# Attention chain, one core: loops written out on every engine, and new orders in layer 1 and at the seams

**Trace summary.** The page is one execution under the profiler, slowest core; times in us unless marked ns, Lnnn a source line. Parts: engine busy times, 40 slices in busy tenths (PEclk is TensorE's granted clock), DMA queues, the critical chain, the costliest instruction groups (busy, mean ns, idle before and its releaser), DMA issues.

```text
span 3184.1 us, 41022 instructions
## 1 busy us (share of the span) xinstructions
PE 2961.9 (93%) x11316; PEld 2064.4 (65%) x11316; DVE 2318.2 (73%) x2654; ACT 2150.8 (68%) x3269; POOL 2311.7 (73%) x1617
## 2 busy tenths in 40 slices
PE   6999998999899999999989999899998999989998
PEld 4777765665577776566557777666656777756664
DVE  6888876666688886666668888666667888866664
ACT  3777776776477776677647777667755777767774
POOL 1888886667288898677728888867763888876666
PEclk9999999999999999999999999999999999999999
DMA  4777750000467775000056777400015777730000
GB/s 112 162 170 170 168 122 17 13 16 34 121 156 170 167 171 117 17 13 13 33 131 157 167 169 168 113 14 13 13 40 142 168 165 170 167 86 13 13 13 33
DMA packets 313903, 311.95 MB, mean 98 GB/s; under 512 B 36706, under 2 KB 299490, under 8 KB 313826
## 3 DMA queue, kind: packets, MB, share of 16 engines
q1 hardware_dynamic: 312576, 310.78, 40.8%
q10 hardware_dynamic: 1250, 0.23, 0.0%
HBM read 25.66 MB, written 8.39 MB: 11 GB/s over the span
## 4 chain that ended last, share of the span: by engine, by line
PE 35%; POOL 31%; issue 24%; DVE 3%; ACT 3%; SPq 2%; DMA 1%; POOLq 0%; ACTq 0%; DVEq 0%
POOL operands_r L1456 24%; PE bank_pair L761 13%; PE score_slot L684 12%; PE bank_pair L770 5%; SPq L530 2%; POOL work L1473 2%; DVE st L1137 2%; POOL operands_r L1530 1%; ACT work L883 1%; POOL x_stage L1476 1%; PE score_slot L599 1%; POOL x_residual L1481 1%; PE score_slot L723 1%; PE score_slot L731 1%; POOL weights_spread L1462 0%
## 5 line engine op out<-in xcount | busy, mean ns | idle before, releaser
L599 PE MATMUL score_slot<-operands_r 128*128 128x512 f32 x3072 | 794.4, 401 | 69.0 <-ACT work L872 59.6
L1456 POOL TENSOR_TENSOR operands_r<-acc,operands_r 128x1024 fp32r<-128x1024 f32 x256 | 608.3, 2396 | 298.1 <-ACT operands_r L895 297.7
L1137 DVE TENSOR_REDUCE st<-score_slot 128x1 f32<-128x1024 f32 x496 | 592.7, 1220 | 309.3 <-PE score_slot L684 304.4
L883 ACT ACTIVATE work<-score_slot,st 128x1024 f32<-128x1024 f32 x496 | 552.9, 1115 | 382.5 <-DVE st L1137 328.9
L1174 DVE TENSOR_REDUCE st<-score_slot 128x1 f32<-128x1024 f32 x496 | 595.2, 1210 | 209.2 <-PE score_slot L599 199.8
L1530 POOL TENSOR_TENSOR operands_r<-work,operands_r 128x1024 fp32r<-128x1024 f32 x256 | 604.3, 2378 | 191.6 <-ACT operands_r L967 191.6
L599 PEld LDWEIGHTS score_slot<-operands_r 128*128 128x128 f32 x3072 | 568.8, 190 | 245.5 <-ACT work L872 95.2
L872 ACT ACTIVATE work<-score_slot,st 128x1024 f32<-128x1024 f32 x512 | 568.0, 1110 | 186.1 <-DVE st L1174 161.5
L1456 POOL TENSOR_TENSOR operands_r<-work,operands_r 128x1024 fp32r<-128x1024 f32 x256 | 607.6, 2395 | 97.4 <-ACT operands_r L895 96.9
L1131 DVE STREAM_TRANSPOSE work<-work 128x1024 f32<-128x1024 f32 x512 | 619.4, 1228 | 14.9 <-ACT work L872 5.3
L684 PE MATMUL score_slot<-operands_r 128*128 128x512 f32 x1984 | 571.5, 422 | 20.2 <-ACT work L883 7.9
(11 more groups left out here) (158 smaller groups left out, 2652.9 us busy)
## 6 DMA issues: line engine op xcount, KB each, us to landing
acc<-work SPq DMA_DIRECT2D x1024, 128.0 KB, 2.3
work<-work SPq DMA_DIRECT2D x1024, 128.0 KB, 2.4
work<-in_x SPq DMA_DIRECT2D x16, 512.0 KB, 5.8
x_residual<-in_x SPq DMA_DIRECT2D x16, 512.0 KB, 5.3
x_stage<-in_x SPq DMA_DIRECT2D x32, 256.0 KB, 2.8
x_stage<-x_residual SPq DMA_DIRECT2D x32, 256.0 KB, 2.3
out<-x_residual SPq DMA_DIRECT2D x16, 512.0 KB, 3.5
wk_sb<-wk_t ACTq DMA_DIRECT2D x1, 64.0 KB
```

What stands on the lines that cost most here:

```text
L599: ins = mm(s[:, c * N:(c + 1) * N], a[:, t * P:(t + 1) * P], kk[:, q * QW + c * N:q * QW + (c + 1) * N], start=first, stop=last)
L883: act.activation(f[:, q, t, :], home.bank[:, :], ACT.Exp, bias=nm1[:, q, t:t + 1], accum_out=z1[:, q, t:t + 1]).then_inc(home.s_free, 1)
L1137: dve.tensor_reduce(nm1[:, q, t:t + 1], home.bank[:, :], AXX, ALU.max, negate=True).then_inc(s_max1, 1)
L1456: pool.tensor_tensor(in_blocks(ptl[i]), swapped_pair(n), in_blocks(pth[i].bitcast(F32)), ALU.subtract).then_inc(s_lod, 1)
```

**Old kernel.**

| | busy us | share of the span |
|---|---|---|
| TensorE matmuls (PE) | 2961.9 | 93% |
| TensorE weight loads (PEld, overlapping) | 2064.4 | 65% |
| VectorE (DVE) | 2318.2 | 73% |
| ScalarE (ACT) | 2150.8 | 68% |
| GpSimd (POOL) | 2311.7 | 73% |
| span of the profiled execution | 3184.1 | |
| the profiled execution's own time | 3185.9 | |
| median of three runs | 3188.33 | |

**Computes.**

```python
# layer 0 (per image; x is 128 x 4096)
xn = group_norm(x, 32 groups) * gamma + beta
q, k, v = wq @ xn + bq, wk @ xn + bk, wv @ xn + bv
weights = softmax(q.T @ k / sqrt(128), axis=-1)      # 4096 x 4096
x = x + wo @ (v @ weights.T) + bo
# layer 1 (theta, phi, g have 64 channels)
theta, phi, g = theta_w @ x + theta_b, phi_w @ x + phi_b, g_w @ x + g_b
attention = softmax(theta.T @ phi, axis=-1)          # 4096 x 4096
out = g @ attention
return x + W_w @ out + W_b
```

**Patch.** Every hardware loop (`Fori`) over batches, groups and iterations becomes a loop of the program that builds the kernel, on all five instruction streams, so that every instruction stands in the code once for each time that it runs. The counts that were worked out in registers become constants. Beside it, the orders of the tokens change in the merged stage (the fifth list of `PE_ORDER_0` and `ACT_ORDER_0`), in layer 1 (`PE_ORDER`, `ACT_ORDER`, `DVE_ORDER`, `POOL_ORDER`) and in the turn. The `batch` functions of ScalarE, VectorE and GpSimd change as TensorE's does.

```diff
--- before.py
+++ after.py
@@ -55,7 +55,7 @@
               "W2 B-2 S0 B-1 S1 B0 S2 S3 B1".split(),
               "B-2 S0 S1 B-1 S2 B0 S3 Q B1 Y B2".split(),
               "S0 S1 B-1 S2 W0 S3 B0 B1 W1".split(),
-              "F1 B-2 B-1 F2 B0 B1 W2 U4 B2 U5 B3 U6 U7".split())
+              "B-2 F1 F2 B-1 B0 B1 U4 U5 B2 B3 U6 W2 U7".split())
@@ -65,7 +65,7 @@
                "O2 J1 E0 J2 E1 E2 J3 E3 J4 J5".split(),
                "E0 J2 E1 E2 O2 J3 Q E3".split(),
                "J0 Y J1 X E0 E1 W0 J2 O2 E2 J3 E3 J4 J5".split(),
-               "J2 F1 F2 J3 O2 U4 O1 U5 U6 U7".split())
+               "F1 F2 J2 O2 J3 U4 O1 U5 U6 U7".split())
@@ -135,39 +135,43 @@
-PE_ORDER = ('SSPPSPSP', 'TPSSPPSSP', 'PSSPPSSP', 'PGSSPSSPP')
-ACT_ORDER = ('E0 H6 E1 E2 H7 E3'.split(),
+PE_ORDER = ('SSPPSSPP', 'TPSSPPSSP', 'PSSPPSSP', 'PGSSPSSPP')
+ACT_ORDER = ('E0 E1 H6 E2 H7 E3'.split(),
              'T0 H6 E0 E1 E2 E3 H7'.split(),
-             'E0 E1 H6 E2 E3'.split(),
-             'H3 E0 E1 D0 E2 E3 D1 H6 H7'.split())
+             'H6 E0 E1 E2 E3 H7'.split(),
+             'E0 E1 D0 E2 E3 D1 H6 H7'.split())
 DVE_ORDER = ('M0 M1 M2 M3'.split(),
-             'A0 T0 M0 M1 M2 B0 M3'.split(),
+             'A0 T0 M0 M1 M2 M3 B0'.split(),
              'M0 M1 A1 M2 M3'.split(),
-             'A2 G0 M0 M1 D0 M2 M3 R0 D1 W0 A3 R1 W1'.split())
+             'A2 G0 M0 M1 D0 M2 M3 R0 W0 D1 A3 R1 W1'.split())
 POOL_ORDER = ('G0 L2 L3'.split(),
-             'G0 L2 L3 L6'.split(),
-             'G0 L3'.split(),
-             'G0 L2 L3 T0 R0 R1'.split())
-PE_TURN = "P M P P P P E P P F K0 P G O0 K1 P P P O1 Q P P K2 P S0 P K3 O2 P S1 O3 V0 V1 S2 S3 V2 V3".split()
-ACT_TURN = "H H H R H K0 K1 H Q K2 H E0 K3 V0 E1 V1 E2 E3 V2 V3".split()
-DVE_TURN = "C T N F B A0 G A1 O0 K0 O1 K1 A2 Q K2 M0 R0 A3 K3 M1 O2 V0 R1 O3 M2 M3 V1 R2 R3 V2 V3".split()
-POOL_TURN = "G0 L L G1 L L L G2 L G3 L L".split()
+             'G0 L2 L3'.split(),
+             'L2 G0 L3'.split(),
+             'L2 G0 L3 R0 T0 R1'.split())
+PE_TURN = "P M P E P P P P O0 P F K0 P G O1 Q P P K1 K2 P P S0 K3 O2 P P P P S1 V0 O3 V1 S2 S3 V2 V3".split()
+ACT_TURN = "H H H R H H K0 Q K1 K2 H E0 K3 E1 V0 E2 V1 E3 V2 V3".split()
+DVE_TURN = "C T A0 N F B A1 G O0 K0 O1 Q K1 K2 A2 M0 O2 K3 A3 M1 R0 O3 V0 M2 R1 M3 R2 V1 V2 R3 V3".split()
+POOL_TURN = "G0 L L G1 L L L L L G2 G3 L".split()
 OF_LAST = "PAOHL"
 PROLOGUE = [(what[0].lower(), int(what[1:] or 0), 0 if what == "V1" else None)
...
@@ -542,7 +546,7 @@
                 sp.dma_start(xs[:, :], xr[:, 0:N]).then_inc(s_xs, 16)
                 sp.wait_ge(s_w1[1], b * NG + 1)
                 stats_chunk(slice(N, 2 * N))
-                with sp.Fori(0, NG - 2) as g:
+                for g in range(0, NG - 2):
                     gi = Groups(sp, b, g, NG)
                     sp.wait_ge(s_bs, gi(1, NG + 2))
                     sp.dma_start(xs[:, :], xr[:, bass.ds(g * N + N, N)]).then_inc(s_xs, 16)
@@ -555,22 +559,17 @@
             load_weights(sp, w[0::2])
             for c in range(NQ):
                 load_residual(None, 0, c)
-            with sp.Fori(0, B - 1) as b:
+            for b in range(B):
                 for q in range(NQ):
                     swap_blocks(b, 0, q, True)
-                with sp.Fori(1, NG) as g:
+                for g in range(1, NG):
                     for q in range(NQ):
                         swap_blocks(b, g, q, False)
-                x_chunks(b, b + 1)
-                end_of_batch(b, b + 1)
-                out_and_in(b, b + 1)
-            for q in range(NQ):
-                swap_blocks(B - 1, 0, q, True)
-            with sp.Fori(1, NG) as g:
-                for q in range(NQ):
-                    swap_blocks(B - 1, g, q, False)
-            x_chunks(B - 1, 0)
-            out_and_in(B - 1, None)
+                more = b < B - 1
+                x_chunks(b, (b + 1) % B)
+                if more:
+                    end_of_batch(b, b + 1)
+                out_and_in(b, b + 1 if more else None)
             for c in range(NQ):
                 sp.wait_ge(s_out[c], 16 * B)
@@ -849,18 +848,17 @@
             def batch(b, more):
                 group_0(b, 0, True, False)
-                with pe.Fori(1, NG - 1) as g:
+                for g in range(1, NG - 1):
                     group_0(b, g, False, False)
                 group_0(b, NG - 1, False, True)
                 iteration_1(b, -1, False)
-                with pe.Fori(0, NG - 1) as g:
+                for g in range(0, NG - 1):
                     iteration_1(b, g, True)
                 turn(b + 1, False, more)
-            with pe.Fori(0, B - 1) as b:
-                batch(b, True)
-            batch(B - 1, False)
+            for b in range(B):
+                batch(b, b < B - 1)
...
```

More of the change, by code:

```diff
@@ L1064, in batch @@
                 group_0(b, 0, True, False)
-                with act.Fori(1, NG - 1) as g:
+                for g in range(1, NG - 1):
                     group_0(b, g, False, False)
@@ L1069, in batch @@
                 iteration_1(b, -1, False)
-                with act.Fori(0, NG - 1) as g:
+                for g in range(0, NG - 1):
                     iteration_1(b, g, True)
                 turn(b + 1, False, more)
-            with act.Fori(0, B - 1) as b:
-                batch(b, True)
-            batch(B - 1, False)
+            for b in range(B):
+                batch(b, b < B - 1)
         @block.vector
@@ L1411, in batch @@
                 group_0(b, 0, True, False)
-                with dve.Fori(1, NG - 1) as g:
+                for g in range(1, NG - 1):
                     group_0(b, g, False, False)
@@ L1416, in batch @@
                 iteration_1(b, -1, False)
-                with dve.Fori(0, NG - 1) as g:
+                for g in range(0, NG - 1):
                     iteration_1(b, g, True)
                 turn(b + 1, False, more)
-            with dve.Fori(0, B - 1) as b:
-                batch(b, True)
-            batch(B - 1, False)
+            for b in range(B):
+                batch(b, b < B - 1)
         @block.gpsimd
@@ L1590, in batch @@
                 group_0(b, 0, True, False)
-                with pool.Fori(1, NG - 1) as g:
+                for g in range(1, NG - 1):
                     group_0(b, g, False, False)
@@ L1596, in batch @@
                 iteration_1(b, -1, False)
-                with pool.Fori(0, NG - 1) as g:
+                for g in range(0, NG - 1):
                     iteration_1(b, g, True)
                 turn(b + 1)
-            with pool.Fori(0, B - 1) as b:
-                batch(b, True)
-            batch(B - 1, False)
+            for b in range(B):
+                batch(b, b < B - 1)
 def kernel(**inputs):
```

**Estimate beforehand.** TensorE was taken to bound the kernel nearly everywhere. From 3188.3 us, 11 us for the jumps back and 8 us for new orders were taken off, giving 3169 us, between 3145 and 3188.

**After the run.** Run time went up by 0.8%.

The kernel after takes 3213.19 us in the median (3207.2 to 3215.82, four runs) against 3186.85 us before: the ratio is 1.008, with an interval of 1.0067 to 1.0093. The change makes the kernel 26.3 us slower. The profiled execution took 3215.82 us, with a span of 3214.1 us.

The account below looks back on a forecast made before the run.

Parts of the forecast that it names:

- two jumps back: Outer loop, after batches 0 and 1: VectorE stands 2.49 and 2.65 us; a jump costs about 5.5 us, both 11 us.
- new orders: Merged stage, turn and layer 1 iterations: may recover some 2 us per batch, 8 us over four batches.
- Straight-line code has to be fetched as it goes: Code written out in a row: no gap in the trace where it runs through, so nothing charged.
- The strongest way to a slower kernel: Merged stage and turn: TensorE waits longer for slot releases, 8 us per batch, ending at 3209 us; slower had chance 0.11.
- the steady iterations: Layer 1 iterations: TensorE busy 38.60 of 39 us, so new orders cannot shorten them by more than 0.4 us.

**Why the prediction was wrong.**

The forecast was 3169 us, by a gain of 11 us from two jumps back and 8 us from new orders, with nothing charged for code that runs straight on. The kernel took 3213.19 us.

**The main cause.** Writing out TensorE's loop over the groups of layer 0 makes its code stream in while SyncE issues the transfers that swap blocks of the scores, in series of 16. A 16 KB packet of that code that starts within a series holds it up, by 0.97 us in the mean of 39 cases, and TensorE then lacks the operands that come out of the swap. With that one loop put back in the finished kernel, the time fell from 3213.19 to 3184.07 us; with that one loop written out in the old kernel, it rose from 3187.6 to 3209.7 us. With the other four engines' loops over the groups put back instead, it stayed at 3209.74 us. These parts make up the loss of 26.3 us: 29.1 us for that loop and 6.5 us for the new orders, less 9.3 us for the two jumps back.

**The step that failed: "Straight-line code has to be fetched as it goes, but nothing that runs through in a row shows a gap in this trace, so I charge nothing."** It should have been charged 22 to 29 us, as the two runs on that loop measured. The trace of before did hold the price. Its packets of TensorE's code come where the code ran straight on there too, behind the seams of the batches. Twelve series of transfers with one such packet within them took 10.49 us in the mean from first to last issue, against 9.71 us without. The steps from one group to the next behind a seam took 51.2 us in the mean (eight steps with 11 packets), and those in the loop 49.9 us (twenty with one packet), though they differ in more than the packets. The mistake was to look for gaps marked "issue" on the engine whose code is fetched. TensorE does not stand still for its own code here. SyncE's transfers do, and the gap on TensorE is then booked to ScalarE or GpSimd, at the end of a chain of waits.

That TensorE is not starved by the fetch itself is seen in layer 1, where its code streams in as well but nothing is swapped. Timeline of VectorE, kernel after, the marks of two iterations:

```profile
621.60 0.42 DVE L1257 TENSOR_TENSOR setup_only<-score_slot,gbbe 128x256 f32<-128x256 f32 x1 [0.89 <-PE score_slot L730]
...
660.96 0.42 DVE L1257 TENSOR_TENSOR setup_only<-score_slot,gbbe 128x256 f32<-128x256 f32 x1 [0.89 <-PE score_slot L730]
```

The DMA queues of the same stretch:

```profile
q1 hardware_dynamic: 288, 0.52, 3.8%
q8 instruction: 1, 0.02, 0.1%
q14 instruction: 2, 0.02, 0.1%
```

The iteration takes 39.4 us with a fetch, as it did in the loop before. Layer 1 as a whole holds 32 fetches instead of 7 and takes 1103.3 us against 1105.3 us.

**The two jumps back of the loop over batches, forecast at 11 us together.** The right mechanism, somewhat too large. The first two turns (from the last iteration of layer 1 to the next batch's first group) became 6.8 and 6.0 us shorter, and the new orders alone shorten them by 1.4 and 2.1 us; 5.4 and 3.9 us remain for the jumps, 9.3 us together. The two gaps in VectorE's stream at the first jump, 2.49 and 2.65 us, are no longer there. The forecast gave these two numbers for both jumps; at the second the trace of before has 2.17 and 2.20 us:

```profile
1634.68 0.16 DVE L1410 TENSOR_TENSOR fold<-vec,fold 128x1 f32<-128x1 f32 x1 [2.17 <-issue]
1637.04 2.36 DVE L1174 TENSOR_REDUCE st<-score_slot 128x1 f32<-128x1024 f32 x2 [2.20 <-issue]
```

**The new orders, forecast to gain 8 us.** Wrong in sign: with all loops kept, they made the kernel 6.5 us slower (3194.05 against 3187.6 us). They win 5.0 us in the three turns between batches. They lose 6.4 us in the first two steps of layer 0 behind each seam (409.5 to 415.9 us), for a reason that stays open, and 3.7 us in the last turn, which went from 49.9 to 53.6 us. The merged stage, in which layer 0 ends while layer 1 begins, moved by 1.0 us only (300.7 to 301.7 us), although TensorE's idle time there was what the forecast counted on. These are single executions, and the runs of either kernel spread over 10 us or more. The last turn has no next batch whose work could fill the places that the new order leaves. That reason for the last turn was read from the program and not tried.

**"The strongest way to a slower kernel", named at 3209 us.** The number came close by luck: that way had TensorE waiting in the merged stage and the turns, and those were at 302.0 and 295.5 us in sum, against 300.7 and 305.8 us before. The loss was in layer 0, 28.9 us of it in the steady groups, which the forecast held to be unchanged.

**That the steady iterations cannot gain.** Right: those of layer 1 stayed at 39.4 us (39.6 us with the new orders and all loops kept), and the groups of layer 0 got no faster than 49.9 us.

The Trainium skill, page "Runtime: NRT & Kernel Launch", section "Instruction fetch mechanics", says that an engine fetches its code in blocks of 16 KiB over a DMA queue of its own, and that crossing a block's border is mostly hidden. The trace agrees on the size for TensorE (1.49 MB in 91 packets), but not for the other engines, whose packets are half of that (0.75 MB in 91). The border is hidden from the engine that crosses it, as layer 1 shows; it was not hidden from the transfers of another engine, at 0.97 us each in the mean, and the measurement decides.

The same section says that a taken branch to code that is no longer at hand makes the engine wait for a fetch. The gaps of 2.49 and 2.65 us at the first jump back to a new batch agree, with five 8 KB packets of code within the 25 us around them (825 to 850 us) and none at the same seam of the kernel after (830 to 862 us).

How a packet of code stops the swaps is shown in part. SyncE's next transfer follows the end of the code packet, 0.43 us behind it in the median. Behind the longest of these packets (280.37 to 282.15 us in the kernel after), seven swap packets of 1 KB start one after another, 0.09 to 0.12 us apart, and then SyncE issues again; that looks like the work left over on one DMA engine that the code had kept busy. The Trainium skill, page "DMA: Bandwidth & Descriptors", section "Queues, rings and completion order", says that a DMA engine takes turns between the queues that have work for it and drains a whole packet of one before it switches. A 16 KB packet of 1.78 us ahead of swap packets of 1 KB would fit, if what the profile lists as a packet is one in that sense; no run here shows which of the 16 DMA engines carries which packet.

**What to carry to other kernels.**

Before a loop is written out, ask whose code then has to be streamed in and what the transfer queues are doing at that time: here one engine's loop, within a stage that keeps the DMA engines 73% busy, cost 22 to 29 us, more than the 9.3 us that the two jumps back gave. Keep the loop where the transfers lie on the path and their issue is already dense, and write it out where the jump itself leaves a gap; with TensorE's loop over the groups of layer 0 kept and the rest written out, the kernel took 3184.07 us, the only one of five variants that was not slower than before. Look in the trace before at the transfers of other engines while code is fetched, and not only at the engine whose code it is: the price of a fetch may already stand there.

**What the runs showed of the hardware.**

- A fetch of 16 KB of TensorE's code that starts within a series of SyncE's transfers makes the series longer by 0.97 us in the mean (39 fetches in the kernel after; a series of 16 takes 9.71 us without one), and the next transfer is issued 0.43 us after the end of the code packet in the median. A fetch of 8 KB for the other engines costs next to nothing: 21 series with one and no fetch of TensorE's took 9.77 us in the mean.
- The cost is not bandwidth: the packets of TensorE's code take 0.2% of the time of the 16 DMA engines, and around one of them (280.2 to 282.9 us in the kernel after) the engines' busy share falls to nearly nothing for about half of the 2.7 us.
- Written out in full, and with the new orders, the program runs in fewer instructions of the counted kinds (35176 against 41022), since the arithmetic on loop registers and the branches are gone, and is 0.8% slower; the new orders alone leave 41019.
